# One x buffer pair instead of a second load of x, with layernorm and projections at later steps of the attention loop

### What is the reference?

```python
# x: (16, 512, 384) f32; adj: (16, 512, 512) f32; 12 heads of 32
h = jnp.maximum(_layernorm(x, axis=-1), 0.0)
x = x + _L0_gnn_ref(h, adj, Wq, bq, Wk, bk, Wv, bv, beta)
...
# _L0_gnn_ref:
q, k, v = heads(h @ Wq + bq), heads(h @ Wk + bk), heads(h @ Wv + bv)
scores = jnp.einsum('bhqd,bhkd->bhqk', q, k) / sqrt(32)
scores = jnp.where(adj > 0, scores + beta * adj, -9e15)
probs = softmax(scores)
out = jnp.einsum('bhqk,bhkd->bhqd', probs, v)     # heads joined again
...
# then the convolution layer, left as it is
x = x + _L1_gnn_ref(jnp.maximum(_layernorm(x), 0.0), adj, ...)
```

### What was edited?

The second load of x (`a_x_res`, for the residual) goes; x has two buffers in turn, and the residual reads the one that layernorm read. The next image's x is loaded behind the stores of x1. Layernorm, transposes of h and the projections of group 0 and v move to later steps, the output transposes use three banks in place of one, and 12 units in place of 11 are moved by VectorE.

```diff
-        x_norm = hand_over.x_or_own
-        x_res = sb("a_x_res", [P, R, D])
+        x_sb = [hand_over.x_or_own, sb("a_x_odd", [P, R, D])]
...
-        DVE_UNITS = [2, 9, 11, 14, 16, 31, 32, 33, 35, 37, 42]
+        DVE_UNITS = [2, 5, 15, 19, 23, 27, 31, 33, 34, 38, 42, 46]
...
-        QK_STEPS = {1: [0, 1, 2, 3, 4, 5], 2: [6, 8, 10, 12, 13, 14], 0: [20, 22, 24, 25, 28, 30]}
-        OUT_STEPS = [6, 7, 8, 10]
-        STATS_STEPS, AGGR_STEPS = [0, 0, 0, 0], [0, 2, 8, 10]
-        Z_STEPS = [13, 14, 15, 17]
-        HT_STEPS = [17, 18, 19]
-        V_STEPS = [22, 23, 26, 30, 31, 34, 38, 40, 41, 42, 45, 46]
+        QK_STEPS = {1: [0, 1, 2, 3, 4, 5], 2: [8, 9, 10, 12, 13, 14], 0: [27, 28, 30, 32, 33, 34]}
+        OUT_STEPS = [5, 6, 7, 10]
+        STATS_STEPS, AGGR_STEPS = [20, 20, 20, 21], [20, 20, 22, 22]
+        Z_STEPS = [24, 24, 24, 24]
+        HT_STEPS = [25, 26, 27]
+        V_STEPS = [31, 33, 34, 36, 37, 38, 41, 42, 43, 44, 45, 46]
...
-        V_BANK, OUT_BANK = [2, 0, 1, 2], 2
+        V_BANK = OUT_BANK = [2, 0, 1, 2]
... SyncE
-                if nxt:
-                    sp.wait_ge(z_ready, b * R + R)
-                    sp.sem_inc(settled_sp, 1)
-                    sp.dma_start(x_norm[:, :, :], x_v[c]).then_inc(x_in, 16)
...
-                        sp.dma_start(x1_v[b - 1][:, r], x1_sb[:, r]).then_inc(x1_free, 16)
-                    if cur:
-                        sp.dma_start(x_res[:, :, :], x_v[b]).then_inc(x_res_in, 16)
+                        sp.dma_start(x1_v[b - 1][:, r], x1_sb[:, r]).then_inc(x1_stored, 16)
                 if nxt:
+                    sp.sem_inc(settled_sp, 1)
+                    sp.dma_start(x_sb[1 - par][:, :, :], x_v[c]).then_inc(x_in, 16)
+                    if prev:
+                        sp.wait_ge(x1_stored, b * R * 16)
+                        sp.sem_inc(settled_sp, 1)
... GpSimd
-                pool.wait_ge(z_ready, c * R + R)
...
-                        if r == 0:
-                            pool.wait_ge(x_res_in, b * 16)
-                        pool.tensor_tensor(x1_sb[:, r], x1_sb[:, r], x_res[:, r], ALU.add
+                        pool.tensor_tensor(x1_sb[:, r], x1_sb[:, r], x_sb[1 - par][:, r], ALU.add
... TensorE
                                 if t == 1:
                                     pe.wait_ge(v_ready, b * R + 2 + m)
+                                elif prev:
+                                    pe.wait_ge(out_scaled, b * R - R + 2 + m)
                                 else:
                                     pe.wait_ge(qk_lo, b * 2 * G + 3 + m)
...
-                        else:
-                            pe.wait_ge(out_scaled, b * R - R + r)
+                        elif r == 3:
+                            pe.wait_ge(out_scaled, b * R - R + 1)
+                        elif cur:
+                            pe.wait_ge(qk_lo, b * 2 * G + 2 + r)
                         for t in range(G):
-                            last = nc.tensor.transpose(ps_mm[OUT_BANK][:, cols(t)], ctx_t[:, t, cols(r)], ident[:, :])
+                            last = nc.tensor.transpose(ps_mm[OUT_BANK[r]][:, cols(t)], ctx_t[:, t, cols(r)], ident[:, :])
```

More of the change, by code:

```diff
@@ L133, in attention_phase @@
         consts_ready = sem("a_consts_ready")
-        x_in, x_res_in, adj_in = sem("a_x_in"), sem("a_x_res_in"), sem("a_adj_in")
+        x_in, adj_in = sem("a_x_in"), sem("a_adj_in")
         neg_steps, neg_ready = sem("a_neg_steps"), sem("a_neg_ready")
@@ L146, in attention_phase @@
         inv_ready, out_mm, out_scaled = sem("a_inv_ready"), sem("a_out_mm"), sem("a_out_scaled")
-        x1_added, x1_free = sem("a_x1_added"), sem("a_x1_free")
-        DVE_UNITS = [2, 9, 11, 14, 16, 31, 32, 33, 35, 37, 42]
+        x1_added, x1_stored = sem("a_x1_added"), sem("a_x1_stored")
+        DVE_UNITS = [2, 5, 15, 19, 23, 27, 31, 33, 34, 38, 42, 46]
         def by_dve(u):
@@ L200, in _ @@
         def _(sp):
-            sp.dma_start(x_norm[:, :, :], x_v[0]).then_inc(x_in, 16)
+            sp.dma_start(x_sb[0][:, :, :], x_v[0]).then_inc(x_in, 16)
             for m, w in enumerate((wq, wk, wv)):
@@ L266, in body @@
                     stack_group(c, 1 - par, 0)
-            sp.dma_start(x_res[:, :, :], x_v[0]).then_inc(x_res_in, 16)
-            sp.sem_inc(x1_free, R * 16)
             stack_group(0, 0, 0)
             walk(sp, body)
-            sp.wait_ge(x1_free, NB * R * 16 + R * 16)
+            sp.wait_ge(x1_stored, NB * R * 16)
         @block.gpsimd
@@ L524, in _, with stats @@
         def _(dve):
-            def stats(c, r):
+            def stats(c, par, r):
                 if r == 0:
@@ L528, in stats @@
                     dve.wait_ge(aggr_done, c * R)
-                nc.vector.bn_stats(bn[:, r, :], x_norm[:, r]).then_inc(stats_done, 1)
+                nc.vector.bn_stats(bn[:, r, :], x_sb[par][:, r]).then_inc(stats_done, 1)
             def aggregate(c, r):
@@ L536, in aggregate, with normalise @@
                 nc.vector.bn_aggr(mean_var[:, r, :], bn[:, r, :]).then_inc(aggr_done, 1)
-            def normalise(c, r):
+            def normalise(c, par, r):
                 dve.wait_ge(rstd_ready, c + 1)
                 dve.wait_ge(ht_mm, c * C)
-                nc.vector.tensor_scalar(z[:, r], x_norm[:, r], mean_var[:, r, 0:1], rstd[:, r:r + 1],
+                nc.vector.tensor_scalar(z[:, r], x_sb[par][:, r], mean_var[:, r, 0:1], rstd[:, r:r + 1],
                                         ALU.subtract, ALU.mult).then_inc(z_ready, 1)
@@ L582, in body @@
                             dve.wait_ge(inv_ready, b)
-                            dve.wait_ge(x1_free, b * R * 16)
+                            if not cur:
+                                dve.wait_ge(x1_stored, b * R * 16 - R * 16)
                         nc.vector.tensor_tensor(
                             x1_sb[:, r].rearrange("p (h d) -> p h d", d=HD),
-                            ps_mm[OUT_BANK][:, 0:D].rearrange("p (h d) -> p h d", d=HD),
+                            ps_mm[OUT_BANK[r]][:, 0:D].rearrange("p (h d) -> p h d", d=HD),
                             inv_sum[:, r, :].unsqueeze(2).to_broadcast([P, H, HD]), ALU.mult
@@ L591, in body @@
                             if n == STATS_STEPS[r]:
-                                stats(c, r)
+                                stats(c, 1 - par, r)
                         for r in range(R):
@@ L596, in body @@
                             if n == Z_STEPS[r]:
-                                normalise(c, r)
+                                normalise(c, 1 - par, r)
                         if n - 2 in HT_STEPS:
@@ L627, in _ @@
             for r in range(R):
-                stats(0, r)
+                stats(0, 0, r)
             for r in range(R):
@@ L631, in _ @@
             for r in range(R):
-                normalise(0, r)
+                normalise(0, 0, r)
             dve.wait_ge(consts_in, 64)
```

### Where does the old version spend its time?

The page is one execution under the profiler, slowest core; times in us unless marked ns, Lnnn a source line. Parts: engine busy times, 40 slices in busy tenths (PEclk is TensorE's granted clock), DMA queues, the critical chain, the costliest instruction groups (busy, mean ns, idle before and its releaser), DMA issues.

```text
span 2474.2 us, 59971 instructions
## 1 busy us (share of the span) xinstructions
PE 2372.0 (96%) x19446; PEld 2147.6 (87%) x19446; DVE 1819.1 (74%) x4487; ACT 1422.4 (57%) x3190; POOL 1054.9 (43%) x1085
## 2 busy tenths in 40 slices
PE   6999999999999999997999999999999999999997
PEld 5888888888888888875899999999999999999897
DVE  5777777777777777765768778677687786877866
ACT  4888888888888888876433332333333333333232
POOL 2223332123223332120357556465574654746646
PEclk9999999999999999998999999999999999999999
DMA  5456555555566556544201011010020100201000
GB/s 156 113 145 159 147 137 145 146 127 123 136 152 158 141 137 152 144 92 115 94 18 46 24 41 45 17 43 26 17 68 6 54 26 17 68 0 60 27 1 27
DMA packets 123599, 207.15 MB, mean 84 GB/s; under 512 B 18416, under 2 KB 63984, under 8 KB 123376
## 3 DMA queue, kind: packets, MB, share of 16 engines
q1 hardware_dynamic: 123376, 204.28, 31.3%
HBM read 78.39 MB, written 25.17 MB: 42 GB/s over the span
## 4 chain that ended last, share of the span: by engine, by line
PE 31%; POOL 10%; issue 7%; DVE 4%; ACT 1%; POOLq 0%; DVEq 0%; ACTq 0%
PE b_ps_rows L989 14%; PE b_ps_mixed L1022 9%; PE b_ps_u L976 5%; POOL b_rows L901 2%; POOL z_or_y L893 2%; POOL z_or_y L895 2%; DVE b_z L1157 2%; PE b_ps_t L962 1%; PE b_ps_t L1006 1%; POOL b_at_diag L879 1%; POOL b_rstd_m L886 1%; POOL b_rstd_x L857 1%; PE b_ps_u L981 0%; ACT b_h_hi L1069 0%; DVE b_mixed L1228 0%
## 5 line engine op out<-in xcount | busy, mean ns | idle before, releaser
L501 ACT ACTIVATE a_probs<-a_probs,a_neg_max 128x512 f32<-128x512 f32 x768 | 553.0, 721 | 78.3 <-DVE a_neg_max L615 75.3
L379 PE MATMUL a_ps_probs_t<-a_ident,a_probs 128*128 128x128 f32 x3072 | 463.5, 273 | 4.2 <-ACT a_probs_t L494 1.8
L379 PEld LDWEIGHTS a_ps_probs_t<-a_ident,a_probs 128*128 128x128 f32 x3072 | 380.7, 141 | 82.6 <-DVE a_probs_t L624 5.8
L989 PE MATMUL b_ps_rows<-b_w_hi,b_h_lo 128*128 128x384 f32 x1152 | 403.2, 350 | 6.5 <-DVE b_full L1210 6.4
L494 ACT ACTIVATE a_probs_t<-a_ps_probs_t 128x512 f32<-128x512 f32 x592 | 351.1, 593 | 86.1 <-PE a_ps_probs_t L379 81.5
L989 PE MATMUL b_ps_rows<-b_w_hi,b_h_hi 128*128 128x384 f32 x1152 | 387.6, 336 | 0.0
L989 PE MATMUL b_ps_rows<-b_w_lo,b_h_hi 128*128 128x384 f32 x1152 | 387.5, 336 | 0.0
L901 POOL TENSOR_TENSOR b_rows<-b_full,b_rows 128x384 fp32r<-128x384 f32 x256 | 270.1, 1055 | 264.8 <-ACT b_rows L1093 263.4
L368 PE MATMUL a_ps_scores<-a_stack 128*128 128x512 f32 x768 | 341.2, 444 | 16.2 <-DMA a_stack<-a_qk_src 14.3
L615 DVE CUSTOM_DVE_ANT_0 a_probs<-a_ps_scores,a_neg_adj_odd 128x512 f32<-128x512 f32 x384 | 261.4, 686 | 125.1 <-PE a_ps_scores L368 114.8
L615 DVE CUSTOM_DVE_ANT_0 a_probs<-a_ps_scores,neg_adj_or_x 128x512 f32<-128x512 f32 x384 | 262.2, 686 | 109.5 <-PE a_ps_scores L368 104.5
(11 more groups left out here) (140 smaller groups left out, 4881.0 us busy)
## 6 DMA issues: line engine op xcount, KB each, us to landing
a_stack<-a_qk_src SPq DMA_DIRECT2D x768, 128.0 KB, 2.6
adj_or_delta<-in_adj_dram SPq DMA_DIRECT2D x16, 1024.0 KB, 8.5
x_or_own<-in_x_dram SPq DMA_DIRECT2D x16, 768.0 KB, 4.6
a_x_res<-in_x_dram SPq DMA_DIRECT2D x16, 768.0 KB, 4.8
x_dram<-a_x SPq DMA_DIRECT2D x64, 192.0 KB, 2.1
out_dram<-z_or_y SPq DMA_DIRECT2D x64, 192.0 KB, 2.2
b_adj_even<-in_adj_dram SPq DMA_DIRECT2D x8, 1024.0 KB, 5.2
b_adj_odd<-in_adj_dram SPq DMA_DIRECT2D x8, 1024.0 KB, 7.1
```

The lines of the kernel that those rows point to most:

```text
L379: last = nc.tensor.transpose(ps_probs_t[u % 2][:, cols(k)], probs[:, u % 4, cols(k)], ident[:, :])
L501: act.activation(probs[:, n % 4, :], probs[:, n % 4, :], ACT.Exp, scale=-1.0, bias=neg_max[:, n:n + 1], accum_out=row_sum[:, par, r, h:h + ...
L989: last = nc.tensor.matmul(ps_rows[k % 2][:, 0:D], h_part[a][:, c, cols(r)], w_part[b][:, l, m, c, :], start=(c == 0 and n == 0), stop=(c = ...
```

### What were the times without the change?

| what | value |
|---|---|
| median of three runs | 2475.91 us (2474.87 to 2476.99) |
| the profiled execution | 2475.91 us, span 2474.2 us |
| granted TensorE clock, mean of the span | 0.991 |
| PE busy | 2372.0 us (96%) |
| PE weight loads busy | 2147.6 us (87%) |
| DVE busy | 1819.1 us (74%) |
| ACT busy | 1422.4 us (57%) |
| POOL busy | 1054.9 us (43%) |
| DMA moved | 207.15 MB |

### What was predicted before the run?

TensorE was taken to bound the attention phase (138.56 of 140 us busy). Gains of 3 us filling, 2 us drain and 0.2 us x 14 images, about 8 us, gave 2468 us against 2475.91, range 2454 to 2484.

### Did it help?

Slower: a run takes 2.5% more time than it did.

| kernel | median | lowest to highest | ratio to the kernel before (95% interval) |
|---|---|---|---|
| before | 2476.31 us | 2474.87 to 2476.99 | |
| changed | 2547.05 us | 2538.67 to 2554.88 | 1.0249 (1.021 to 1.0288) |

The change makes the kernel slower by 71 us. The profiled execution has a span of 2551.5 us, 77.3 more than before, at a granted clock of 0.983 against 0.991. The spread of the changed kernel is about eight times that of before, which suggests that something in it depends on a race of times. All 21 timed executions of it lie between 2522.4 and 2564.7 us, with their median at 2538.7, so that the loss is 62 us by these and 71 by the four of the table. The profiled execution, at 2553.2 us, is one of the long ones.

A forecast was written before the change was run, and what follows sets the result against it.

The forecast's parts named there:

- GpSimd's waits were called worth almost nothing: Attention phase: GpSimd's waits and the 768 KB reload of x lie off TensorE's path, so removing them gains almost nothing.
- The x load was said to land just in time: Next image's x load, behind the stores: lands 4.8 us later, near 695.7 us, with step 20 near 696.
- Three us for the filling: Start of the kernel: VectorE's 5.4 us wait for the second image's x goes, giving 3 us on TensorE.
- Two us for the drain: Output transposes, mostly in the drain: three banks remove their waits on the scaling, a gain of 2 us.
- 0.2 us less in each image inside the loop: Attention loop: little to win inside an image, 0.2 us for each of 14 images.
- The way to the other side: Failed margins or the closer chain stall TensorE 1 us in each image, giving 2486 us; chance of slower 0.19.
- a closer chain: Transposes of h at steps 25 to 27, projections from 27, four normalises in one 1.9 us burst; might stall TensorE.
- The stack transfers, the other margin I doubted: Stack group 0, waiting for a split four steps later, lands near 664 us, just ahead of the next image's scores.

### Why was the prediction wrong?

**The main cause.** About 60 of the 71 us come from two things, and both lie in the order of work, not in its amount. Without GpSimd's wait for the normalise, GpSimd's mask operation starts beside normalises on VectorE, and one of these then takes 7.25 us in place of 0.48. And the one load of x that is left lands about 1.7 us after VectorE is ready for it in each image, which holds up TensorE. With the wait and the second, early load of x put back, and all new step tables kept, the kernel takes 2487.0 us; the changed kernel takes 2547.1 and the kernel before 2476.3. The last 10 us are not explained. Put back alone, the wait gives 31 us (2515.6) and the second load 42 us (2505.3); measured from 2538.7 us, the median of all 21 timed executions of the changed kernel, 23 and 33 us.

**GpSimd's waits were called worth almost nothing.** This step failed. The diff drops GpSimd's wait until the normalise of x is over, and the prediction priced it at nothing since it lies off TensorE's path. It kept two instructions apart. Without it the mask operation (7.1 us) starts when the adjacency rows land, and a normalise that starts beside it takes 7.25 us in place of 0.48:

```profile
71.65 7.09 POOL L299 TENSOR_SCALAR a_neg_adj_odd<-adj_or_delta 128x2048 f32<-128x2048 f32 x1
78.95 2.15 POOL L303 TENSOR_SCALAR adj_or_delta<-adj_or_delta,a_neg_beta 128x2048 f32<-128x2048 f32 x1 [0.21 <-POOL a_neg_adj_odd L299]
81.17 4.49 POOL L306 TENSOR_TENSOR a_neg_adj_odd<-a_neg_adj_odd,adj_or_delta 128x2048 f32<-128x2048 f32 x1
```

```profile
71.71 14.17 DVE L540 TENSOR_SCALAR z_or_y<-a_x_odd,a_mean_var,a_rstd 128x384 f32<-128x384 f32 x4
```

This is the second image's x in the changed kernel (GpSimd above, VectorE below; start, duration): four normalises fill the 14 us of GpSimd's three operations, and TensorE stands still for 12.0 us. It happens in both kernels traced without the wait and with the new steps: with the stats at step 20 the adjacency rows have landed three us before (68.65 us), and the mask and the normalises start together behind the same small operation of GpSimd. In the loop of the profiled execution it happens in three of 13 images, which take 81 us where their neighbours take 72.8. With the wait back, all 64 normalises take 469 to 480 ns. And the wait taken out of the kernel before, where the normalises end 4 us or more before the mask starts, changes nothing (2476.06 against 2475.74 us, all normalises 469 to 480 ns). VectorE instructions that read PSUM do not suffer: no shift of the 768 in the changed kernel took more than 0.70 us. Beside a mask operation that ran from 604.50 to 611.60 us, the shift and the split of h, which read PSUM, kept their 0.69 us:

```profile
606.00 0.68 DVE L616 CUSTOM_DVE_ANT_0 a_probs<-a_ps_scores,a_neg_adj_odd 128x512 f32<-128x512 f32 x1
606.61 0.69 DVE L546 SCALAR_TENSOR_TENSOR a_h_lo<-a_ps_mm,a_h_hi 128x512 fp32r<-128x512 f32 x1
```

The Trainium skill, SBUF — State Buffer, section Who interferes with whom, names a cause: a VectorE instruction in a mode that uses two SBUF ports, which an SBUF-to-SBUF tensor_scalar can enter, shares a port pair with GpSimd, and whichever starts first holds it for the whole instruction. By that rule, the trace agrees: 7.25 us beside an operation of 7.1 to 7.3, and nothing for instructions that read PSUM. The port itself is not seen in a trace; that the overlap is the cause is shown by the run with the wait put back.

**The x load was said to land just in time.** This step failed too. I put the landing near 695.7 us and step 20 near 696, in the times of one image of the kernel before, and took a margin of 0.3 us as a fit. That image can't show such a margin: over 14 images of the kernel before, the load in this place lands 11.4 to 12.8 us after the last residual addition starts. And the time of use was not that of the changed kernel. In the image read, VectorE finished the shift of step 19 at 695.40 us and then did a copy and a split of h, which the new tables put elsewhere:

```profile
694.72 0.68 DVE L615 CUSTOM_DVE_ANT_0 a_probs<-a_ps_scores,a_neg_adj_odd 128x512 f32<-128x512 f32 x1
...
695.32 0.69 DVE L624 COPY a_probs_t<-a_ps_probs_t 128x512 f32<-128x512 f32 x1
695.92 0.68 DVE L547 SCALAR_TENSOR_TENSOR a_h_lo<-a_ps_mm,a_h_hi 128x512 fp32r<-128x512 f32 x1
```

In the changed kernel, as means of 14 images and counted from the start of the last residual addition, the load is issued at 8.0 us (7.4 before), takes 4.9 us, close to the 4.8 I had read, and so lands at 12.9. VectorE is ready for it at 11.3; before, it ended even the shift of step 19 only at 12.1. The stats wait about 1.7 us for x in each image, VectorE holds up the shift, and TensorE waits 1.8 us. The granted clock falls behind some of these stalls (0.55 in the three us behind one): from 140 to 1020 us its mean is 0.98 with only GpSimd's wait back, and 1.00 with the early load back too. That early load takes 28.6 us off the kernel, 2.2 us an image. The late x also makes the normalises late enough to meet the mask in the loop; with an early x and no wait of GpSimd they met only in the first image.

**Three us for the filling.** The lines were misread. Of the two waits of VectorE for x in the kernel before, the one of 5.4 us is for the first image, at the start of the kernel, and the one of 10.0 us is for the second:

```profile
5.46 1.94 DVE L529 BATCH_NORM_STATS2 a_bn<-x_or_own 128x6 f32<-128x384 f32 x4 [5.46 <-DMA x_or_own<-in_x_dram]
...
39.94 1.94 DVE L529 BATCH_NORM_STATS2 a_bn<-x_or_own 128x6 f32<-128x384 f32 x4 [9.98 <-DMA x_or_own<-in_x_dram]
```

The change does remove the second, and the first shift comes 3.6 us sooner (38.3 against 41.9 us). But at step 20 only 0.5 us of it is left (68.1 against 68.6), and with the collision out of the way the first residual addition comes at 118.1 us against 118.6. The kernel before with only GpSimd's wait taken out has it at 120.1, so 0.5 us is less than two executions differ by. Where the 3 us went is open.

**Two us for the drain.** The waits of the output transposes on the scaling are gone, as said, but no gain is seen: the last two images and all behind them take 1448.0 us against 1448.2.

**0.2 us less in each image inside the loop.** Wrong in sign: with both causes removed an image still takes 70.7 us, 0.9 more than before, the last 10 us of the kernel. This part stays open. With both put back, spreading layernorm over steps 16 to 24 gave 2496.6 us and its old steps 2494.1, both slower, so the bursts alone do not explain it, and the waits for stacks are only 0.3 us an image. From 140 to 1020 us TensorE is busy 865.4 us of 880 (869.3 before) at full clock, so about two thirds of the 0.9 us is longer busy time for the same work and one third idle. Twelve units for VectorE in place of eleven, the three output banks and the later projections were never put back one by one.

**The way to the other side.** I named 1 us of stall an image from failed margins and a closer chain, for 2486 us. The failed margin was the right kind of cause, but it came to 2.2 us an image, and it set off a second loss, the collisions, that I had not seen at all. The stack transfers, the other margin I doubted, held: in the changed kernel TensorE waits 2.4 us for them in 13 images.

### What carries over to other kernels?

- A wait that looks idle may keep two engines off each other. Before calling it free, ask which instruction it kept from running beside which, above all an SBUF-to-SBUF tensor_scalar on VectorE beside GpSimd, and look in the trace for instructions of one shape whose longest is many times their median.
- A transfer that landed 0.3 us ahead of its use by one image of the old trace was late in the new one. Read such a margin over many images, and the time of use without the work that the change moves away; a load as close as this wants a buffer that lets it go earlier. Here the second load of x is 12.6 MB of traffic, and the changed kernel was 42 us faster with it (33 us, from the median of its 21 executions).
- On an engine that is busy 99% of the time and loses its clock behind some of its stalls, price a stall by what the clock costs behind it too, and judge step tables together: layernorm was slower in both other places tried, with the units of VectorE left as they were.

### What did the runs show of the hardware?

- One VectorE tensor_scalar of 128x384 f32 took 7.25 us in place of 0.48 when it started beside GpSimd's 128x2048 operation. That operation itself took 7.09 to 7.27 us in the four cases of the trace, against 7.10 to 7.12 in the other twelve. A normalise that was already under way when the mask operation started (530.66 us, four normalises until 530.81) was not held up: the four took 1.65 us.
- After TensorE had stood 2.05 us its granted clock was 0.88 and then 0.55 over the next six us, and after 4.97 us it was 0.50 for 3.2 us, near 1.2 in place of 2.4 GHz; the same 32 matmuls took 1.93 us behind the stall and 1.08 at full clock.
